# A cross-attention and expert-attention block on one core: another order of the users of a shared PSUM bank and of the transfers in the first stage

## The chip, the cores and the metric

One core of one Trainium2 chip runs the whole program. The metric is the device time of one execution in microseconds; the number of a kernel is the median of its runs.

## What is computed

Sixteen batches of 112 tokens with 256 features pass through two blocks with residuals. The change touches only the first one, cross-attention with 16 heads of 16 features over a context of 375 tokens per batch:

```
x = x + cross(layernorm(x), ctx, tau, delta)       # q, k, v, softmax, output projection
x = x + ffn(layernorm(x))                          # 8 heads, 8 experts, top 2
cross: q = xn @ Wq.T + bq; k = ctx @ Wk.T + bk; v = ctx @ Wv.T + bv
       p = softmax((q k^T * tau + delta) / sqrt(16)); out = (p v) @ Wo.T + bo
```

## The kernel before

The program has three stages, each a block with a hand-written instruction stream per engine: `cross_block` (about the first 425 us), `attend_block`, and a last one with the expert products. Engines meet by semaphores alone, so each engine runs its stream strictly in order and a wait holds everything that stands behind it.

`cross_block` is software-pipelined over the batches. Every engine runs `step(b)` for b from -2 to 17, and a step is cut into 12 units, u = 0 to 11. In step b three or four batches are worked on at once:

- batch b + 3: its context and its input are loaded; ScalarE rounds the context (`c_high`), GpSimd takes the rest (`c_low`, into `a_cl`), VectorE takes the input's statistics and norm;
- batch b + 2: TensorE makes k in two halves (`k_project(b + 2, 0)` at u = 0, which waits for `c_low`, and half 1 at u = 3), q (`x_transpose`, `q_project`) and v; ScalarE and VectorE split k (`k_high`, `k_low`) and q; SyncE stacks them for all heads in `a_kst` and `a_qst` with 4 transfers for each half of k (`stack_k`) and 6 for q (`stack_q`);
- batch b + 1: scores over all keys (`scores`), whose row maxima (`maximum`, eight groups at the units in `S_AT`) are transposed in two halves (`max_transpose`, `max_high`, `max_low`) and brought into `a_qst` by `maxima`;
- batch b: the transposed scores (`scores_t`, twelve units), exponentials and the products with v (`weighted`);
- batch b - 1: division (`attended`), `attention_transpose`, `output_project`, `residual_sum` (x1 = output + x + bias, its statistics), norm `x2_norm`; x1 lies in the same buffer `a_xb` into which `load_residual` brings x and on which GpSimd's `residual` adds the bias;
- batch b - 2: `x2_transpose`, split (`x2_high`, `x2_low`), store.

PSUM bank 4 is shared by six users of a step: the transposes of x, of the attention and of x2, the q projection, and the two transposes of maxima. Each waits by a semaphore until the last reader of the user before is done. So the order of the six is written in two places: in the `step` functions and in these waits.

GpSimd's stream of step b is q_low(b + 2), residual(b - 1), v_split(b) (two passes over a slice of the expert weights), inverse_root(b + 3), inverse_root2(b - 1), c_low(b + 3). SyncE issues some 24 transfers a step, one after the other:

```
if has(b + 2): stack_k(b + 2, 1); stack_q(b + 2)
if has(b - 1): store_x1(b - 1)
if has(b + 1): maxima(b + 1, 0)
if has(b):     load_residual(b)      # waits for x2 and the x1 store of b - 1
```

Of the kernel before, what the change touches and what calls it, by code (L numbers as in the profile page):

```python
# [105 lines left out]
def cross_block(nc, t, dr):  # L106
# [5 lines left out]
    with ExitStack() as ctx:  # L112
# [57 lines left out]
        def has(b):  # L170
            return 0 <= b < B

        @block.sync
        def _(sp):
# [67 lines left out]
            def step(b):  # L242
                if has(b + 1):
                    load_values(b + 1)
                if has(b + 3):
                    load_ctx(b + 3)
                    load_x(b + 3)
                if has(b):
                    maxima(b, 1)
                if has(b + 2):  # L250
                    stack_k(b + 2, 0)
                if has(b - 2):
                    store_x2(b - 2)
                if has(b + 2):
                    stack_k(b + 2, 1)
                    stack_q(b + 2)
                if has(b - 1):
                    store_x1(b - 1)
                if has(b + 1):
                    maxima(b + 1, 0)  # L260
                if has(b):
                    load_residual(b)

            load_ctx(0)
            sp.dma_start(flat(w_full["wk"]), dr["wk"]).then_inc(s["wk_in"], 16)
# [18 lines left out]
        @block.gpsimd  # L284
        def _(pool):
            g = nc.gpsimd

            def c_low(b):
                pool.wait_ge(s["c_hi"], b + 1)
                g.tensor_tensor(cl[:], cst[:], ch[:].bitcast(F32), ALU.subtract).then_inc(s["c_lo"], 1)  # L290

            def inverse_root(b):
                pool.wait_ge(s["ve"], b + 1)
                g.tensor_tensor(rstd[:], ve[:], half_pow[0:S, :], ALU.pow).then_inc(s["rstd"], 1)

            def q_low(b):
                pool.wait_ge(s["q_hi"], b + 1)
                if b:
                    pool.wait_ge(s["q_in"], 96 * b)
                g.tensor_tensor(ql[:], qf[:], qh[:].bitcast(F32), ALU.subtract).then_inc(s["q_lo"], 1)  # L300

            def residual(b):
                pool.wait_ge(s["xb_in"], 16 * b + 16)
                if b == 0:
                    pool.wait_ge(s["small_in"], 96)
                g.tensor_tensor(xb[:], xb[:], bo[0:S, :], ALU.add).then_inc(s["xb"], 1)

            def v_split(b):
                pool.wait_ge(s["vst_in"], 16 * b + 16)
                hi = t["v_hi"][:, :, b * VCH:b * VCH + VCH]  # L310
                lo = t["v_lo"][:, :, b * VCH:b * VCH + VCH]
                full = t["v_full"][:, :, b * VCH:b * VCH + VCH]
                g.tensor_copy(hi, full).then_inc(s["v_hi"], 1)
                pool.wait_ge(s["v_hi"], b + 1)

                g.tensor_tensor(pool_tick[:], half_pow[:], half_pow[:], ALU.add)
                g.tensor_tensor(lo, full, hi.bitcast(F32), ALU.subtract).then_inc(s["v_lo"], 1)

            def inverse_root2(b):
                pool.wait_ge(s["ve2"], b + 1)  # L320
                g.tensor_tensor(rstd2[:], ve2[:], half_pow[0:S, :], ALU.pow).then_inc(s["rstd2"], 1)

            def clear(i):
                g.memset(kst[i][:].bitcast(F32), 0.0).then_inc(s[f"zeros{i}"], 1)
                g.memset(qst[i][:].bitcast(F32), 0.0).then_inc(s[f"zeros{i}"], 1)

            g.memset(half_pow[:], -0.5).then_inc(s["consts"], 1)
            g.memset(vf[0][:], 1.0).then_inc(s["v_ones"], 1)
            pool.wait_ge(s["consts"], 1)
            c_low(0)  # L330
            inverse_root(0)
            clear(1)
            q_low(0)
            g.memset(vf[1][:], 1.0).then_inc(s["v_ones"], 1)
            g.memset(vf[2][:], 1.0).then_inc(s["v_ones"], 1)
            c_low(1)
            inverse_root(1)
            clear(2)
            q_low(1)
            c_low(2)  # L340
            inverse_root(2)
            for b in range(B + 1):
                if has(b + 2):
                    q_low(b + 2)
                if has(b - 1):
                    residual(b - 1)
                if has(b):
                    v_split(b)
                if has(b + 3):
                    inverse_root(b + 3)  # L350
                if has(b - 1):
                    inverse_root2(b - 1)
                if has(b + 3):
                    c_low(b + 3)

        @block.scalar
        def _(act):
# [57 lines left out]
            def step(b):  # L415
                for u in range(UN):
# [3 lines left out]
                        max_high(b, 1)  # L420
                    if u == 0 and has(b + 2):
                        k_high(b + 2, 0)
                    if u == 0 and has(b - 2):
                        x2_high(b - 2)
                    if u == 1 and has(b + 2):
                        x_copy(b + 2)
                    if u == 2 and has(b - 1):
                        weighted_copy(b - 1)
                    if u == 4 and has(b + 2):
                        q_high(b + 2)  # L430
                    if u == 4 and has(b + 2):
                        k_high(b + 2, 1)
                    if u == 6 and has(b - 1):
                        attention_copy(b - 1)
                    if u == 9 and has(b + 1):
                        max_high(b + 1, 0)
                    if u == 9 and has(b + 3):
                        c_high(b + 3)

# [11 lines left out]
        def _(dve):  # L451
# [93 lines left out]
            def step(b):  # L545
                for u in range(UN):
                    if u == 0 and has(b):
                        max_low(b, 1)
                    if u == 0 and has(b + 2):
                        k_low(b + 2, 0)  # L550
                    if u == 0 and has(b - 2):
                        x2_low(b - 2)
                    if u in S_AT and has(b + 1):
                        maximum(b + 1, S_AT.index(u))
                    if u == 3 and has(b + 2):
                        q_scaled(b + 2)
                    if u == 4 and has(b - 1):
                        attended(b - 1)
                    if u == 4 and has(b + 2):
                        k_low(b + 2, 1)  # L560
                    if u == 5 and has(b + 3):
                        stats(b + 3)
                    if u == 7 and has(b + 2):
                        values(b + 2, 0)
                    if u == 7 and has(b - 1):
                        residual_sum(b - 1)
                    if u == 9 and has(b + 2):
                        values(b + 2, 1)
                    if u == 9 and has(b + 1):
                        max_low(b + 1, 0)  # L570
                    if u == 10 and has(b - 1):
                        x2_norm(b - 1)
                    if u == 10 and has(b + 3):
                        norm(b + 3)

# [21 lines left out]
        def _(pe):  # L597
# [15 lines left out]

            def x_transpose(b):
                pe.wait_ge(s["xn"], b + 1)
                if has(b - 4):
                    pe.wait_ge(s["x2_lo"], b - 3)
                if has(b - 2):
                    pe.wait_ge(s["m_lo"], 2 * (b - 2) + 2)
                elif b:  # L620
# [51 lines left out]

            def max_transpose(b, n):
                pe.wait_ge(s["mxd"], 2 * b + n + 1)
                if n:
                    pe.wait_ge(s["m_lo"], 2 * b + 1)
                elif has(b - 2):
                    pe.wait_ge(s["at"], b - 1)
                elif b:
                    pe.wait_ge(s["m_lo"], 2 * b)  # L680
                else:
                    pe.wait_ge(s["qf"], 4)
                nc.tensor.transpose(PS[0:4 * QUAD, 4, KD * S + n * S:KD * S + n * S + S], nmd[:, n].rearrange("p a j i -> p (a j i)"), ident[0:S, 0:S]).then_inc(s["mT"], 1)

            def scores_t(b, u):
# [35 lines left out]

            def attention_transpose(b):
                pe.wait_ge(s["af"], b + 1)
                if has(b + 3):
                    pe.wait_ge(s["qf"], 2 * (b + 3) + 2)
                elif b:
                    pe.wait_ge(s["x2_lo"], b)
                transposed(af).then_inc(s["aT"], 1)
# [10 lines left out]
            def x2_transpose(b):  # L739
                pe.wait_ge(s["x2"], b + 1)  # L740
                pe.wait_ge(s["at"], b + 1)
                if has(b + 2):
                    pe.wait_ge(s["m_lo"], 2 * (b + 2) + 2)
                transposed(x2).then_inc(s["x2T"], 1)

            def step(b):
                for u in range(UN):
# [3 lines left out]
                        max_transpose(b, 1)  # L751
                    if u == 0 and has(b + 2):
                        k_project(b + 2, 0)
                    if u == 0 and has(b - 2):
                        x2_transpose(b - 2)
                    if u in S_AT and has(b + 1):
                        scores(b + 1, S_AT.index(u))
                    if u == 1 and has(b - 1):
# [6 lines left out]
                        k_project(b + 2, 1)  # L765
                    if u == 3 and has(b - 1):
                        weighted_transpose(b - 1)
                    if u == 5 and has(b - 1):
                        attention_transpose(b - 1)
                    if u == 6 and has(b + 2):  # L770
                        v_project(b + 2, 0)
                        v_project(b + 2, 1)
                    if u == 6 and has(b - 1):
                        output_project(b - 1)
                    if u == 7 and has(b):
                        weighted(b, 0)
                    if u == 8 and has(b + 1):
                        max_transpose(b + 1, 0)
                    if u == 8 and has(b + 2):
                        v_project(b + 2, 2)  # L780

            for b in range(-2, B + 2):
                step(b)
# [864 lines left out]
```

## Time and profile before

| | |
|---|---|
| median of 3 runs | 1284.37 us (1282.78 to 1288.71) |
| the profiled execution | 1277.01 us, span 1275.2 us |
| mean granted TensorE clock | 0.942 |
| busy, share of the span | PE 88%, PEld 76%, DVE 72%, ACT 36%, POOL 15% |
| first stage | about 0 to 425 us |

PE is TensorE's matmul, PEld its weight load, DVE VectorE, ACT ScalarE, POOL GpSimd, SP SyncE (SPq and POOLq are their sequencers). An L number is a line of the kernel before. A granted clock of 1.0 is 2.4 GHz and 0.5 is 1.2 GHz. A row of the timeline gives the start in us, the duration in us, engine, line, operation, what it writes and reads, and in brackets the idle time of the engine before it and what ended it.

### The profile page before, as it was taken

Reading aid. Unit: us, or ns where it says so; the run is one execution under the profiler, and the core shown is the slowest. Engines: PE = TensorE matmul, PEld = TensorE weight load, DVE = VectorE, ACT = ScalarE, POOL = GpSimd, SP = SyncE. Lnnn points to the kernel's source line nnn. Section 1 sums busy time; section 2 is a strip of 40 time slices with the busy share of each in tenths; the row PEclk is TensorE's granted clock in tenths of the full one; section 3 lists DMA queues with packets and bytes.
Section 4 is the critical chain, followed back from the end, with each engine's and each line's share of the span. In section 5 each row is a group of like instructions: output and inputs, shape, how many; then the busy total and the mean of one; then the engine's idle time right before and its main releaser. Section 6 shows DMA issues by size and latency. Waiting matters only on the chain. (4 is left out here: it accounts for less than half of the span.)

```text
span 1275.2 us, 21925 instructions
## 1 busy us (share of the span) xinstructions
PE 1120.0 (88%) x7682; PEld 964.8 (76%) x7682; DVE 919.8 (72%) x2016; ACT 458.4 (36%) x1128; POOL 194.3 (15%) x177
## 2 busy tenths in 40 slices
PE   3678878877877599999999999998969999999998
PEld 2567767766665477788888889998967888888887
DVE  4666666656653478978968865666558898898896
ACT  1244444434433132332222222434444344444343
POOL 4232322322321120000000002334312000000000
PEclk9799889978877799999999999999979999999999
DMA  6677667766750530110100013557666656766663
GB/s 123 125 116 142 115 122 129 122 129 111 121 100 19 163 109 25 41 41 26 54 25 24 31 32 110 150 151 203 170 209 211 222 197 220 229 221 206 217 203 107
DMA packets 169911, 161.63 MB, mean 127 GB/s; under 512 B 61132, under 2 KB 162208, under 8 KB 169824
## 3 DMA queue, kind: packets, MB, share of 16 engines
q1 hardware_dynamic: 169824, 160.50, 48.7%
q8 instruction: 52, 0.85, 0.3%
q14 instruction: 35, 0.29, 0.1%
HBM read 113.71 MB, written 22.53 MB: 107 GB/s over the span
## 5 line engine op out<-in xcount | busy, mean ns | idle before, releaser
L1523 PE MATMUL ps<-c_ow,c_wh 128*128 (+1 forms) x896 | 319.3, 401 | 12.8 <-DVE c_wl L1478 12.8
L1524 PE MATMUL ps<-c_ow,c_wl 128*128 (+1 forms) x896 | 252.4, 282 | 0.0
L1135 DVE SCALAR_TENSOR_TENSOR b_acc<-ps,b_gate,b_acc 128x128 f32<-128x128 f32 x672 | 184.6, 343 | 55.0 <-ACT b_acc L1020 54.1
L1523 PEld LDWEIGHTS ps<-c_ow,c_wh 128*128 128x128 f32 x896 | 170.1, 190 | 56.2 <-issue 11.5
L1462 ACT CAST c_wh<-ps 128x512 fp32r<-128x512 f32 x224 | 131.4, 587 | 192.9 <-DVE ps L1484 148.9
L1265 PE MATMUL ps<-v_hi,b_x2r 128*128 128x512 f32 x560 | 184.0, 399 | 2.6 <-DVE b_acc L1135 2.6
L538 DVE TENSOR_REDUCE a_nm<-ps 112x2 f32<-112x750 f32 x128 | 120.0, 937 | 76.3 <-PE ps L669 74.3
L1524 PEld LDWEIGHTS ps<-c_ow,c_wl 128*128 128x128 f32 x896 | 170.9, 191 | 0.0
L1484 DVE TENSOR_TENSOR ps<-c_cx,c_gb 128x512 f32<-128x512 f32 x224 | 153.9, 710 | 20.0 <-DMA c_gb<-gscr 13.0
L1478 DVE TENSOR_TENSOR c_wl<-ps,c_wh 128x512 fp32r<-128x512 f32 x224 | 153.8, 687 | 20.0 <-ACT c_wh L1462 11.1
L413 ACT ACTIVATE a_pf<-ps 125x448 f32<-125x448 f32 x192 | 102.3, 541 | 170.8 <-PE ps L694 170.3
L1020 ACT ACTIVATE b_acc<-ps,b_gate 128x128 f32<-128x128 f32 x224 | 80.6, 369 | 230.9 <-PE ps L1265 205.6
L694 PE MATMUL ps<-a_qst,a_kst 128*125 128x224 f32 x384 | 90.8, 329 | 45.6 <-DMA a_qst<-a_mx 45.1
L1265 PEld LDWEIGHTS ps<-v_hi,b_x2r 128*128 128x128 f32 x560 | 106.1, 189 | 29.0 <-DVE b_acc L1135 3.4
L1265 PE MATMUL ps<-v_lo,b_x2r 128*128 128x512 f32 x280 | 111.3, 397 | 0.0
L1265 PE MATMUL ps<-b_late_hi,b_x2r 128*128 128x512 f32 x336 | 110.5, 396 | 0.0
L694 PEld LDWEIGHTS ps<-a_qst,a_kst 128*125 128x125 f32 x384 | 66.3, 210 | 54.1 <-issue 46.5
L957 POOL TENSOR_TENSOR b_att<-b_att,b_rden 112x896 f32<-112x896 f32 x16 | 26.9, 1684 | 405.0 <-DVE b_rden L1163 405.0
L1282 PE MATMUL ps<-b_x2a,b_qk_hi 128*128 128x224 f32 x512 | 87.7, 275 | 0.0
L669 PE MATMUL ps<-a_kst,a_qst 114*112 114x376 f32 x256 | 73.8, 372 | 12.6 <-DVE a_nm L538 10.4
L1282 PE MATMUL ps<-b_x2a,b_qk_lo 128*128 128x224 f32 x256 | 72.6, 283 | 8.9 <-DVE b_qk L1157 8.9
L1282 PEld LDWEIGHTS ps<-b_x2a,b_qk_hi 128*128 128x128 f32 x512 | 78.0, 193 | 0.0
(155 smaller groups left out, 1709.7 us busy)
## 6 DMA issues: line engine op xcount, KB each, us to landing
c_gb<-gscr SPq DMA_DIRECT2D x56, 1024.0 KB, 5.1
a_kst<-a_kh SPq DMA_DIRECT2D x64, 188.0 KB
c_ow_full<-in_ow SPq DMA_DIRECT2D x8, 1024.0 KB, 7.3
vscr<-b_acc SPq DMA_DIRECT2D x14, 512.0 KB, 2.6
b_vb<-vscr SPq DMA_DIRECT2D x16, 448.0 KB, 4.4
cscr<-b_cs SPq DMA_DIRECT2D x32, 224.0 KB, 2.4
c_cx<-cscr SPq DMA_DIRECT2D x7, 1024.0 KB, 5.9
a_cst<-in_ctxT SPq DMA_DIRECT2D x16, 376.0 KB, 4.1
```

What stands on the lines that cost most here:

```text
L413: a.activation(pf[n % RING][:], PS[0:KC, 2 + n % 2, 0:4 * S], ACT.Exp).then_inc(s["p"], 1)
L538: v.tensor_reduce(nm[:, n, :, g % QUAD], PS[0:S, 0:2, 0:SK], AX.X, ALU.max, negate=True).then_inc(s["mx"], 1)
L694: m = mm(PS[0:KC, 2 + n % 2, j * 2 * S:(j + 1) * 2 * S], kst[b % 3][:, i, KC * c:KC * c + KC], qst[b % 3][:, i], start=True, stop=True)
L1020: a.activation(acc[i % 2][:, half, h], PS[:, bank(i, n), 0:P], ACT.Copy, scale=gate[:, H * (i - GROUPS[group(i)][0]) + h, e:e + 1]).then_i ...
L1135: v.scalar_tensor_tensor(out=acc[i % 2][:, half, h], in0=PS[:, bank(i, n), k * P:(k + 1) * P], scalar=gate[:, H * (i - GROUPS[group(i)][0] ...
L1265: m = mm(PS[:, bank(i, n)], x2r[:, i % X2_RING, l, k], expert_columns(r, k, h, half * 512), start=(c == 0), stop=(c == 5))
L1282: ins = mm(PS[:, m % 2, 2 * j * S:2 * (j + 1) * S], l[:, k, c], x2a[p % 2][:, r, k], start=(n == 0), stop=(n == 5))
L1462: a.copy(wh[q][:], w[q]).then_inc(s["w_hi"], 1)
L1478: v.tensor_tensor(wl[q][:], w[q], wh[q][:].bitcast(F32), ALU.subtract).then_inc(s["w_lo"], 1)
L1484: v.tensor_tensor(w[q], spread(cx[slot][:, h], 1, 2), gb[odd][:, 2 * q:2 * q + 2], ALU.mult).then_inc(s["w"], 1)
L1523: mm(PS[:, 4 + 2 * slot + i], wh[q][:, e, r], ow[:, he], start=(first and e == 0), stop=False, skip_group_check=True)
L1524: m = mm(PS[:, 4 + 2 * slot + i, 0:D], wl[q][:, e, r], ow[:, he, 0], start=False, stop=False, skip_group_check=True)
```

## The change

In each step of the first stage:

- Bank 4. Before: max_transpose(b, 1), x2_transpose(b - 2) at u 0; x_transpose(b + 2) u 1; q_project(b + 2) u 2; attention_transpose(b - 1) u 5; max_transpose(b + 1, 0) u 8. After: max_transpose(b, 1) u 0; x_transpose(b + 2) u 1; q_project(b + 2) u 2; x2_transpose(b - 2) u 3; max_transpose(b + 1, 0) u 6; attention_transpose(b - 1) u 7. The waits follow.
- output_project(b - 1) goes from u 6 to u 8, residual_sum(b - 1) from u 7 to u 9, x2_norm(b - 1) from u 10 to u 1 of the next step, k_low(b + 2, 1) ahead of attended(b - 1).
- SyncE: stack_k(b + 2, 1) and stack_q(b + 2) ahead of store_x2(b - 2); then the residual load, which is now that of b - 1 (before: that of b); then maxima(b + 1, 0); store_x1(b - 1) last.
- GpSimd: c_low(b + 3) ahead of inverse_root2(b - 1). residual(b - 1) keeps its place.

```diff
 # SyncE, step(b)
                 if has(b + 2):
                     stack_k(b + 2, 0)
+                    stack_k(b + 2, 1)
+                    stack_q(b + 2)
                 if has(b - 2):
                     store_x2(b - 2)
-                if has(b + 2):
-                    stack_k(b + 2, 1)
-                    stack_q(b + 2)
+                if has(b - 1):
+                    load_residual(b - 1)
+                if has(b + 1):
+                    maxima(b + 1, 0)
                 if has(b - 1):
                     store_x1(b - 1)
-                if has(b + 1):
-                    maxima(b + 1, 0)
-                if has(b):
-                    load_residual(b)
 # GpSimd
                     inverse_root(b + 3)
+                if has(b + 3):
+                    c_low(b + 3)
                 if has(b - 1):
                     inverse_root2(b - 1)
-                if has(b + 3):
-                    c_low(b + 3)
 # VectorE, step(b)
-                    if u == 0 and has(b - 2):
-                        x2_low(b - 2)
                     if u in S_AT and has(b + 1):
                         maximum(b + 1, S_AT.index(u))
+                    if u == 1 and has(b - 2):
+                        x2_norm(b - 2)
                     if u == 3 and has(b + 2):
                         q_scaled(b + 2)
+                    if u == 4 and has(b + 2):
+                        k_low(b + 2, 1)
                     if u == 4 and has(b - 1):
                         attended(b - 1)
-                    if u == 4 and has(b + 2):
-                        k_low(b + 2, 1)
+                    if u == 4 and has(b - 2):
+                        x2_low(b - 2)
...
-                    if u == 7 and has(b - 1):
+                    if u == 9 and has(b - 1):
                         residual_sum(b - 1)
...
-                    if u == 10 and has(b - 1):
-                        x2_norm(b - 1)
 # TensorE: the waits on bank 4
             def max_transpose(b, n):
                 pe.wait_ge(s["mxd"], 2 * b + n + 1)
-                if n:
+                if n and has(b - 2):
+                    pe.wait_ge(s["at"], b - 1)
+                elif n:
                     pe.wait_ge(s["m_lo"], 2 * b + 1)
-                elif has(b - 2):
-                    pe.wait_ge(s["at"], b - 1)
...
+                elif has(b - 3):
+                    pe.wait_ge(s["x2_lo"], b - 2)
...
             def attention_transpose(b):
                 pe.wait_ge(s["af"], b + 1)
-                if has(b + 3):
-                    pe.wait_ge(s["qf"], 2 * (b + 3) + 2)
+                if has(b + 2):
+                    pe.wait_ge(s["m_lo"], 2 * (b + 2) + 1)
...
             def x2_transpose(b):
                 pe.wait_ge(s["x2"], b + 1)
                 pe.wait_ge(s["at"], b + 1)
-                if has(b + 2):
+                if has(b + 4):
+                    pe.wait_ge(s["qf"], 2 * (b + 4) + 2)
+                elif has(b + 2):
                     pe.wait_ge(s["m_lo"], 2 * (b + 2) + 2)
```

SyncE's queue in the middle of the stage, before (from the second half of k in one step to the loads of the next; a_kst<-a_k is stack_k, a_qst<-a_q stack_q, x1scr the x1 store, a_qst<-a_mx the maxima, a_xb<-in_x the residual load):

```order
L221 DMA a_qst<-a_qh 16x8x112 [waits a_q_lo,a_q_hi]
L221 DMA a_qst<-a_qh 16x8x112
L221 DMA a_qst<-a_ql 16x8x112
L221 DMA a_qst<-a_qh 16x8x112 x2
L221 DMA a_qst<-a_ql 16x8x112
L237 DMA x1scr<-a_xb 112x256 [waits a_x1]
L227 DMA a_qst<-a_mx 2x4x112 [waits a_m_lo]
L227 DMA a_qst<-a_mx 2x4x112
L189 DMA a_xb<-in_x 112x256 [waits a_x1_out,a_x2]
L240 DMA v_lo_full<-in_vw 128x2x320
```

and after, the same stretch:

```order
L221 DMA a_qst<-a_qh 16x8x112 [waits a_q_lo,a_q_hi]
L221 DMA a_qst<-a_qh 16x8x112
L221 DMA a_qst<-a_ql 16x8x112
L221 DMA a_qst<-a_qh 16x8x112 x2
L221 DMA a_qst<-a_ql 16x8x112
L233 DMA x2scr<-a_x2s 128x448 [waits a_x2_lo,a_x2_hi]
L189 DMA a_xb<-in_x 112x256 [waits a_x1_out,a_x2]
L227 DMA a_qst<-a_mx 2x4x112 [waits a_m_lo]
L227 DMA a_qst<-a_mx 2x4x112
L237 DMA x1scr<-a_xb 112x256 [waits a_x1]
L240 DMA v_lo_full<-in_vw 128x2x320
```

The residual load and the x2 store now stand between q's stack and the maxima, and the x1 store behind them. Before, the load at the end of step b is that of batch b, added on in step b + 1; now it is that of b - 1, added on in this same step b.

GpSimd's stream of one step after the change (a_ql is q_low, a_xb residual, v_hi and v_lo v_split, the a_rstd at L293 inverse_root, a_cl c_low, the a_rstd at L320 inverse_root2):

```order
L299 TENSOR_TENSOR a_ql<-a_qf,a_qh 128x224 [waits a_q_in,a_q_hi]
L305 TENSOR_TENSOR a_xb<-a_xb,a_bo 112x256 [waits a_xb_in]
L312 CAST v_hi<-v_lo_full 128x2x320 [waits a_vst_in]
L315 TENSOR_TENSOR a_pool_tick<-a_half_pow 128x1 [waits a_v_hi]
L316 TENSOR_TENSOR v_lo<-v_lo_full,v_hi 128x2x320
L293 TENSOR_TENSOR a_rstd<-a_ve,a_half_pow 112x1 [waits a_ve]
L289 TENSOR_TENSOR a_cl<-a_cst,a_ch 128x752 [waits a_c_hi]
L320 TENSOR_TENSOR a_rstd<-a_ve,a_half_pow 112x1 [waits a_ve2]
```

Only the last two rows have changed places; residual stands second, as before, ahead of both passes over the weights and of c_low.

## Rows read from the trace of the kernel before

**Rows 1.** Windows view: the middle of the first stage, all engines, granted clock, DMA share
```profile
96.80:353.30 256.50, 203.16 (x2093) 178.21 (x2092) 164.17 (x352) 104.89 (x242) 71.86 (x88) 0.88 0.68 124
```
**Rows 2.** Waits view of PE, 96.8 to 353.3 us: total, times, longest
```profile
PE ps L694 <- DMA a_qst<-a_mx: 32.1, 12, 3.4
PE ps L611 <- DVE a_af L511: 19.2, 11, 1.7
```
**Rows 3.** Timeline of PE: first product of k of batches 3, 4, 8, 10, 15
```profile
74.69 0.65 PE L605 MATMUL ps<-a_ch,a_wk_lo 128*128 128x376 f32 x1
...
96.83 0.42 PE L605 MATMUL ps<-a_ch,a_wk_lo 128*128 128x376 f32 x1
...
188.52 0.66 PE L605 MATMUL ps<-a_ch,a_wk_lo 128*128 128x376 f32 x1
...
233.91 0.45 PE L694 MATMUL ps<-a_qst,a_kst 128*125 128x224 f32 x2 [2.29 <-DMA a_qst<-a_mx]
...
234.22 0.42 PE L605 MATMUL ps<-a_ch,a_wk_lo 128*128 128x376 f32 x1
...
353.30 0.66 PE L605 MATMUL ps<-a_ch,a_wk_lo 128*128 128x376 f32 x1
```
**Rows 4.** Timeline of DVE: second half of k of batches 4, 8 and 10
```profile
106.78 0.60 DVE L471 SCALAR_TENSOR_TENSOR a_kl<-ps,a_bk,a_kh 128x376 fp32r<-128x376 f32 x1
...
200.82 0.60 DVE L471 SCALAR_TENSOR_TENSOR a_kl<-ps,a_bk,a_kh 128x376 fp32r<-128x376 f32 x1
...
244.91 0.26 DVE L509 RECIPROCAL a_rs<-ps 112x16 f32<-112x16 f32 x1
...
245.20 0.42 DVE L511 TENSOR_TENSOR a_af<-ps,a_rs 112x256 f32<-112x256 f32 x1
...
245.54 0.60 DVE L471 SCALAR_TENSOR_TENSOR a_kl<-ps,a_bk,a_kh 128x376 fp32r<-128x376 f32 x1
```
**Rows 5.** Timeline of SyncE's queue in two steps: start, time to issue
```profile
223.78 0.55 SPq L203 DMA_DIRECT2D a_kst<-a_kh  x1
...
230.05 0.60 SPq L221 DMA_DIRECT2D a_qst<-a_ql  x1
230.70 0.58 SPq L237 DMA_DIRECT2D x1scr<-a_xb  x1
231.32 1.35 SPq L227 DMA_DIRECT2D a_qst<-a_mx  x2
...
240.27 0.35 SPq L233 DMA_DIRECT2D x2scr<-a_x2s  x1
246.17 0.55 SPq L203 DMA_DIRECT2D a_kst<-a_kh  x1
...
251.77 1.94 SPq L221 DMA_DIRECT2D a_qst<-a_ql  x1
```
**Rows 6.** Source view of L189 (residual load) and L221 (q's stack)
```profile
L189 SPq DMA_DIRECT2D a_xb<-in_x x16: 317/338/397, 72.3 to 413.7; - x16
...
DMA to landing us min/median/max: 1.9/2.0/2.3
...
L221 SPq DMA_DIRECT2D a_qst<-a_ql x32: 575/599/1950, 28.1 to 371.7; - x32
...
DMA to landing us min/median/max: 2.2/4.1/5.2
```
**Rows 7.** Timeline of POOL over one step
```profile
222.53 0.73 POOL L306 TENSOR_TENSOR a_xb<-a_xb,a_bo 112x256 f32<-112x256 f32 x1
...
225.67 0.55 POOL L294 TENSOR_TENSOR a_rstd<-a_ve,a_half_pow 112x1 f32<-112x1 f32 x1
...
231.68 1.77 POOL L290 TENSOR_TENSOR a_cl<-a_cst,a_ch 128x752 fp32r<-128x752 f32 x1 [1.16 <-ACT a_ch L364]
```
**Rows 8.** Windows view: just after a step's first product of k
```profile
235.00:238.60 3.60, 3.60 (x44) 2.69 (x47) 2.12 (x4) 1.41 (x4) 0.00 (x0) 0.53 0.79 256
```
**Rows 9.** Timeline of PE: the start of step 15
```profile
398.58 0.45 PE L694 MATMUL ps<-a_qst,a_kst 128*125 128x224 f32 x2 [2.07 <-DMA a_qst<-a_mx]
```

More of the change, by code:

```diff
@@ L422, in step @@
                         k_high(b + 2, 0)
-                    if u == 0 and has(b - 2):
-                        x2_high(b - 2)
                     if u == 1 and has(b + 2):
@@ L430, in step @@
                         q_high(b + 2)
-                    if u == 4 and has(b + 2):
                         k_high(b + 2, 1)
-                    if u == 6 and has(b - 1):
+                    if u == 4 and has(b - 2):
+                        x2_high(b - 2)
+                    if u == 6 and has(b + 1):
+                        max_high(b + 1, 0)
+                    if u == 7 and has(b - 1):
                         attention_copy(b - 1)
-                    if u == 9 and has(b + 1):
-                        max_high(b + 1, 0)
                     if u == 9 and has(b + 3):
@@ L550, in step @@
                         k_low(b + 2, 0)
-                    if u == 0 and has(b - 2):
-                        x2_low(b - 2)
                     if u in S_AT and has(b + 1):
                         maximum(b + 1, S_AT.index(u))
+                    if u == 1 and has(b - 2):
+                        x2_norm(b - 2)
                     if u == 3 and has(b + 2):
                         q_scaled(b + 2)
+                    if u == 4 and has(b + 2):
+                        k_low(b + 2, 1)
                     if u == 4 and has(b - 1):
                         attended(b - 1)
-                    if u == 4 and has(b + 2):
-                        k_low(b + 2, 1)
+                    if u == 4 and has(b - 2):
+                        x2_low(b - 2)
                     if u == 5 and has(b + 3):
                         stats(b + 3)
-                    if u == 7 and has(b + 2):
+                    if u == 6 and has(b + 2):
                         values(b + 2, 0)
-                    if u == 7 and has(b - 1):
-                        residual_sum(b - 1)
[L567 to L570, printed above, removed]
-                    if u == 10 and has(b - 1):
-                        x2_norm(b - 1)
+                    if u == 6 and has(b + 1):
+                        max_low(b + 1, 0)
+                    if u == 8 and has(b + 2):
+                        values(b + 2, 1)
+                    if u == 9 and has(b - 1):
+                        residual_sum(b - 1)
                     if u == 10 and has(b + 3):
@@ L615, in x_transpose @@
                 pe.wait_ge(s["xn"], b + 1)
-                if has(b - 4):
-                    pe.wait_ge(s["x2_lo"], b - 3)
                 if has(b - 2):
@@ L674, in max_transpose @@
                 pe.wait_ge(s["mxd"], 2 * b + n + 1)
-                if n:
+                if n and has(b - 2):
+                    pe.wait_ge(s["at"], b - 1)
+                elif n:
                     pe.wait_ge(s["m_lo"], 2 * b + 1)
-                elif has(b - 2):
-                    pe.wait_ge(s["at"], b - 1)
[L679 to L682, printed above, removed]
+                elif has(b - 3):
+                    pe.wait_ge(s["x2_lo"], b - 2)
+                elif has(b + 1):
+                    pe.wait_ge(s["qf"], 2 * (b + 1) + 2)
                 nc.tensor.transpose(PS[0:4 * QUAD, 4, KD * S + n * S:KD * S + n * S + S], nmd[:, n].rearrange("p a j i -> p (a j i)"), ident[0:S, 0:S]).then_inc(s["mT"], 1)
@@ L753, in step @@
                         k_project(b + 2, 0)
-                    if u == 0 and has(b - 2):
-                        x2_transpose(b - 2)
                     if u in S_AT and has(b + 1):
@@ L767, in step @@
                         weighted_transpose(b - 1)
-                    if u == 5 and has(b - 1):
-                        attention_transpose(b - 1)
+                    if u == 3 and has(b - 2):
+                        x2_transpose(b - 2)
                     if u == 6 and has(b + 2):
@@ L772, in step @@
                         v_project(b + 2, 1)
-                    if u == 6 and has(b - 1):
-                        output_project(b - 1)
+                    if u == 6 and has(b + 1):
+                        max_transpose(b + 1, 0)
                     if u == 7 and has(b):
                         weighted(b, 0)
-                    if u == 8 and has(b + 1):
-                        max_transpose(b + 1, 0)
+                    if u == 7 and has(b - 1):
+                        attention_transpose(b - 1)
                     if u == 8 and has(b + 2):
                         v_project(b + 2, 2)
+                    if u == 8 and has(b - 1):
+                        output_project(b - 1)
             for b in range(-2, B + 2):
```

## The prediction

> **What bounds the kernel now.** Only the first stage changes, so I read its windows first. In the middle of it [rows 1] PE is busy 203 of 256.5 us and no engine is full: it is a pipeline that runs at the length of some loop. The distance between two steps is (353.30 - 74.69) / 12 = 23.2 us, from the first product of k of batch 3 to that of batch 15 [rows 3]. The waits view says what PE waits for [rows 2]: 12 times for the maxima to land (32.1 us, 2.7 each) and 11 times for the divided attention (19.2 us, 1.74 each). Together they are 4.4 us of a step, and the change rearranges both.
>
> The timeline shows the loop that these waits belong to. From k's first product to the end of the second half of k's split is 245.54 + 0.60 - 234.22 = 11.9 us [rows 3, 4]; over the twelve steps it goes from 10.55 (106.78 + 0.60 - 96.83) to 12.90 (200.82 + 0.60 - 188.52), mean 12.2. SyncE has been waiting for it and starts at once (245.54 + 0.60 = 246.14, first issue at 246.17 [rows 5]). Ten issues follow, from 223.78 to 230.65 in one step, 6.9 us, and from 246.17 to 253.71 in the next, 7.5 us [rows 5]; over the steps 6.2 to 8.0, and I take 6.9. Then comes the x1 store (0.6), then the maxima at 231.32, and PE starts the next step's first transposed scores at 233.91, 2.6 us later; k's product follows at 234.22 [rows 3]. The loop is 12.2 + 6.9 + 0.65 + 2.6 + 0.3 = 22.7, near the measured 23.2. So **SyncE's queue behind the second half of k closes the loop**, and whatever is put behind the q stack decides.
>
> GpSimd is not in this loop. The residual that it adds in a step was loaded at the end of the step before and has long landed; c_low ends at 231.68 + 1.77 = 233.45 [rows 7], 0.8 us before PE wants it.
>
> **The change part by part.**
>
> 1. *attention_transpose moved from u 5 to u 7.* The 1.74 us wait of PE goes [rows 2]. But it lies behind the scores from which the second half of k is released, outside the part of the loop that PE sets: PE is ahead by that much and waits for the next thing. Worth nothing to the loop.
>
> 2. *k_low(b + 2, 1) ahead of the division.* The division's two instructions start at 244.91 and the split at 245.54 [rows 4], so the split starts about 0.55 us earlier, on the loop: 12.2 becomes 11.7. x2_transpose leaves u 0 (it costs PE some 0.3 us and a short wait for the bank) and returns at u 3, ahead of the same scores, where it waits for q_scaled: about 0.6. These two cancel; the bounds are 0.5 less and 0.5 more. x2_norm's 0.4 us at u 1 falls in VectorE's waits for scores and x2_low's 0.4 us at u 4 is behind the split; neither costs. If VectorE had no wait there, a step would be 0.4 longer.
>
> 3. *SyncE.* The ten issues stay 6.9. Behind them now stand the x2 store (0.35 [rows 5]) and the load of the residual (0.34 [rows 6]) in place of the x1 store (0.6): the maxima go out 0.1 later. That maxima are ready two units sooner gives nothing, since SyncE reaches them no sooner.
>
> 4. *The residual load, the step that decides.* It is now the load of batch b - 1, issued at the end of step b, and residual(b - 1) stands second in GpSimd's stream of step b. **Everything behind it on GpSimd waits for that landing**: both passes over the weights, inverse_root(b + 3) and c_low(b + 3), for which k_project(b + 3, 0) waits as the first large work of the next step. Moving c_low ahead of inverse_root2 doesn't help; it stays behind residual. On VectorE residual_sum at u 9 waits too, and behind it the last maximum and norm(b + 3).
>
> When does the load land? It is issued 0.45 after the q stack (the x2 store 0.35 and gaps). Alone it lands in 2.0 [rows 6]. Here six stack transfers are in flight ahead of it: the last of them lands 4.1 after its own issue [rows 6], and the load is issued about 1.05 after that one. If it lands just behind that one, this is 3.1. The bounds are 2.0 and 5.2 - 1.05 = 4.2; I take 3.1, since the place in the queue is that of the crowded case.
>
> From the start of residual to the end of inverse_root is 225.67 + 0.55 - 222.53 = 3.7, and c_low is 1.77 [rows 7]: 5.5. ScalarE's half, which c_low also needs, comes much earlier. The landing and the release of PE cost some 0.05 each.
>
> The new loop: 11.7 + 6.9 + 0.45 + 3.1 + 5.5 + 0.1 = **27.8 us**. VectorE's branch of it is shorter: residual (0.7), sum and statistics (1.25), last maximum (0.9), copy (0.2) end about 3.1 after the landing, before c_low. So 27.8 - 23.2 = 4.6 us a step, for the twelve distances from batch 3 to 15: **+55 us**.
>
> 5. *The ends.* Step 13 has no c_low any more but still the load behind the stack, and its last maximum waits for it: +2. Steps 14 and 15 have no stacks: there the load is early, and the waits for the attention (1.74) and for the maxima (2.07 at 398.58 [rows 9]) go: about -5. In step 16 x2_transpose(14) comes later, ahead of the last attention: +1. Together -2, between -6 and +3. Nothing changes in the later stages.
>
> The sum: 1277.0 of the profiled execution + 55 - 2 = 1330. The median shown is 7.4 above that execution, so I forecast 1337.
>
> On landing times, the Trainium skill ("DMA: Bandwidth & Descriptors", section "Anatomy of one DMA") gives a DMA a fixed cost of about 2.0 us and bytes / 436 GB/s; for these 115 KB that makes an estimate of 2.3 us, and by it a step would be 27.0. The trace agrees for a load alone (2.0) but not for transfers issued in a row (4.1), which is why the sum takes 3.1.
>
> **The rivals.**
>
> *The load lands as if alone.* The x1 store, which is behind the q stack now, keeps SyncE's queue no busier than the load will. If the landing takes 2.0 and the split comes at the short end (11.2), the loop is 11.2 + 6.9 + 0.45 + 2.0 + 5.6 = 26.2: 12 x 3.0 - 2 = +34, 1318. For it: rows 6 for L189. Against: all those loads were issued with the queue nearly empty.
>
> *PE's clock stays low for longer.* Just after a step's first product the granted clock is 0.53, 1.2 GHz for nearly all of it, though PE is busy without a gap [rows 8]; PE had waited 2.3 us before [rows 3]. Now it would wait some 7 us a step. If as much again of the stretch to the split runs at 1.2 GHz, about 3 us of work takes half as long again: +1.5 a step, +18, 1355. Against: the clock can fall and come back while PE waits, and then costs no more than now. On this the Trainium skill ("TensorE: Matmul & The Clock Gate", section "HAM oscillation") says that idle gaps throttle the array and that the products after them run cold; the trace agrees that it happens once a step.
>
> *Faster: the load is not on the path.* If GpSimd got the residual early enough, the loop would be that of the maxima with the shorter split: 11.7 + 6.9 + 0.8 + 2.6 + 0.3 = 22.3, or 0.9 less a step, and with the ends 12 x -0.9 - 2 = -13: 1271. It decides once the load lands 4.6 us sooner than in my sum. For it speaks only that both waits of rows 2 are addressed; against it the program's own order, in which the load cannot be issued before the ten stack issues, nor they before the split. With every term at its low end (10.0, 6.2, 0.45, 2.0, 5.6) the loop is still 24.3, 1.1 longer than now. Only a term that I have overlooked could turn this.
>
> *No effect.* It needs the loop's loss to be just the ends' gain: less than 1 us a step.
>
> **How the numbers follow.** Forecast 0.72, landing as if alone 0.12, low clock 0.10, faster 0.04, no effect 0.02. All low ends give 12 x 1.1 - 6 = +7, all high ends (12.9, 8.0, 0.45, 4.2, 5.6 = 31.2) +96; but a mean over twelve steps lies at neither. I take 1.6 us a step to both sides, 19 us, which also takes in the two slower rivals: 1316 to 1357. Faster by over 0.5% (about what a measurement of this kernel can tell from no change) 0.04, within it 0.02, slower 0.94.
>
> **What would show it.** In the profile after: a step of about 27.8 us; PE waiting before k's first product (L605 then) for POOL's a_cl, 12 times, about 2.4 us each behind a shorter wait for the last maximum; POOL's a_xb waiting for the landing of a_xb, 12 times and some 11 us each; the wait for a_af gone; landings of the residual load near 3.1. I am wrong if POOL starts residual soon after q_low, if k's first product still follows the landing of the maxima, or if a step is under 24 us.

## The result

The changed kernel takes 1331.3 us (median of 4 runs, 1327.19 to 1335.44) against 1283.6 us before; the ratio is 1.0379, with a 95% interval of 1.0343 to 1.0416. The forecast was 1337, between 1316 and 1357. The profiled execution took 1329.72 us with a span of 1327.9 us: 52.7 more than that of before, where the sum had +53. The medians differ by 47.7 only, since the profiled execution of before (1277.01) was faster than each of its four timed runs (1279.72 to 1288.71).

The waits of PE from 96 to 409 us (twelve steps), in the waits view of the kernel after; the columns are total, times, longest:

```profile
PE ps L690 <- DMA a_qst<-a_mx: 32.1, 12, 3.2
PE ps L679 <- DVE a_nmd L541: 26.6, 12, 2.4
PE ps L603 <- POOL a_cl L289: 21.4, 12, 1.8
```

The change addresses both waits of [rows 2]. The one for the divided attention has gone. The one for the maxima is as long as it was, and behind it PE now waits for the last maximum and then for c_low: 6.7 us a step in all, against 4.4. The same view for POOL and DVE:

```profile
POOL a_xb L305 <- DMA a_xb<-in_x: 130.2, 12, 11.4
```

```profile
DVE a_xb L514 <- POOL a_xb L305: 54.1, 12, 5.0
```

GpSimd stands still for 10.9 us a step until the residual has landed, and VectorE for 4.5 us until it is added. One turn of the loop, in the timeline of the kernel after, by engine (PE, with the first product of k of batches 3, 10, 11 and 15):

```profile
76.44 0.44 PE L603 MATMUL ps<-a_ch,a_wk_lo 128*128 128x376 f32 x1
...
267.77 0.68 PE L603 MATMUL ps<-a_ch,a_wk_lo 128*128 128x376 f32 x1 [1.78 <-POOL a_cl L289]
...
295.21 0.68 PE L603 MATMUL ps<-a_ch,a_wk_lo 128*128 128x376 f32 x1 [1.79 <-POOL a_cl L289]
...
407.94 0.68 PE L603 MATMUL ps<-a_ch,a_wk_lo 128*128 128x376 f32 x1 [1.78 <-POOL a_cl L289]
```

VectorE, SyncE and GpSimd in that step:

```profile
278.85 0.60 DVE L469 SCALAR_TENSOR_TENSOR a_kl<-ps,a_bk,a_kh 128x376 fp32r<-128x376 f32 x1
```

```profile
279.47 0.55 SPq L203 DMA_DIRECT2D a_kst<-a_kh  x1
...
285.08 0.60 SPq L221 DMA_DIRECT2D a_qst<-a_ql  x1
285.77 1.61 SPq L233 DMA_DIRECT2D x2scr<-a_x2s  x1
287.49 0.37 SPq L189 DMA_DIRECT2D a_xb<-in_x  x1
287.91 1.37 SPq L227 DMA_DIRECT2D a_qst<-a_mx  x2
291.04 0.33 SPq L237 DMA_DIRECT2D x1scr<-a_xb  x1
```

```profile
289.76 0.72 POOL L305 TENSOR_TENSOR a_xb<-a_xb,a_bo 112x256 f32<-112x256 f32 x1 [10.86 <-DMA a_xb<-in_x]
...
292.87 0.55 POOL L293 TENSOR_TENSOR a_rstd<-a_ve,a_half_pow 112x1 f32<-112x1 f32 x1
293.39 1.76 POOL L289 TENSOR_TENSOR a_cl<-a_cst,a_ch 128x752 fp32r<-128x752 f32 x1
```

Read from 267.77 on: the split ends at 279.45, SyncE issues until 285.68, the residual load goes out at 287.49, GpSimd starts with it at 289.76, c_low ends at 293.39 + 1.76 = 295.15, and PE starts k's first product of the next batch at 295.21. That is 27.4 us. On average a turn takes (407.94 - 76.44) / 12 = 27.6 us, against 23.2 before [rows 3]. Read in the same way in all twelve turns, the parts are on average 11.9 us to the end of the split, 6.5 for the issues, 1.0 until the load goes out, 2.8 until GpSimd starts and 5.4 until c_low ends; PE starts 0.06 later. The source view of the load in the kernel after gives its landing:

```profile
L189 SPq DMA_DIRECT2D a_xb<-in_x x16: 348/367/1584, 94.7 to 468.4; - x16
...
DMA to landing us min/median/max: 2.1/2.5/3.8
```

### The profile page after: what moved, and what is told of

It reads as the page before. It is cut to its first block and busy times, and to the rows that moved or that the text cites. A ratio compares the mean times of both kernels' runs of the same rounds, so it can differ in the third digit from the quotient of the medians.

```text
span 1327.9 us, 21925 instructions
## 1 busy us (share of the span) xinstructions
PE 1137.1 (86%) x7682; PEld 965.9 (73%) x7682; DVE 925.8 (70%) x2016; ACT 460.9 (35%) x1128; POOL 194.3 (15%) x177
## 5 line engine op out<-in xcount | busy, mean ns | idle before, releaser
L1521 PEld LDWEIGHTS ps<-c_ow,c_wh 128*128 128x128 f32 x896 | 169.9, 190 | 55.4 <-issue 10.9
L690 PE MATMUL ps<-a_qst,a_kst 128*125 128x224 f32 x384 | 87.9, 320 | 46.8 <-DMA a_qst<-a_mx 43.7
```

Source lines behind the costliest of these rows:

```text
L690: m = mm(PS[0:KC, 2 + n % 2, j * 2 * S:(j + 1) * 2 * S], kst[b % 3][:, i, KC * c:KC * c + KC], qst[b % 3][:, i], start=True, stop=True)
L1521: mm(PS[:, 4 + 2 * slot + i], wh[q][:, e, r], ow[:, he], start=(first and e == 0), stop=False, skip_group_check=True)
```

## The experiments

All are compared with the kernel before on the same chip. "Step" is the distance from k's first product of batch 3 to that of batch 15, divided by 12, read from the timeline as above.

**1. The load alone, moved early.** From the changed kernel:

```diff
                     stack_k(b + 2, 0)
-                    stack_k(b + 2, 1)
-                    stack_q(b + 2)
+                if has(b - 1):
+                    load_residual(b - 1)
+                if has(b + 2):
+                    stack_k(b + 2, 1)
+                    stack_q(b + 2)
                 if has(b - 2):
                     store_x2(b - 2)
-                if has(b - 1):
-                    load_residual(b - 1)
```

> The changed kernel with one move: SyncE issues the residual load of b - 1 behind the first half of k's stack, ahead of the second half and of q's stack. Theory (the late load, and GpSimd's stream behind it, sets the step): the wait of GpSimd for the landing goes, k's first product waits for the maxima again, a step takes 21.8 to 23.0 us instead of 27.6, and the time is 1260 to 1285, about 50 to 65 below the changed kernel. Rival (the new order of bank 4, or the later residual_sum and norm on VectorE, costs the time): the step stays above 26 us and the time above 1315.

Measured: 1256.1 us, ratio to before 0.978 (0.9725 to 0.9838); step (333.71 - 74.87) / 12 = 21.6. PE still waits for the maxima, but no longer for c_low or the last maximum (waits view, 96 to 340 us, twelve steps):

```profile
PE ps L691 <- DMA a_qst<-a_mx: 27.5, 12, 2.7
PE ps L666 <- DVE a_nm L537: 8.5, 22, 0.5
```

So moving one transfer takes away all of the loss, and what is then left of the change is a gain of about 2%. Step and time both lie just under the ranges stated (21.8 to 23.0, 1260 to 1285). Experiment 5 shows where that comes from. The early load takes longer to land, 5.0 us in the median (source view of L189), and GpSimd waits 23.0 us for it in the whole stage, but nothing of this reaches PE.

**2. GpSimd's order alone.** From the changed kernel, load still late:

```diff
-                if has(b - 1):
-                    residual(b - 1)
                 if has(b):
                     v_split(b)
 ...
                 if has(b + 3):
                     c_low(b + 3)
+                if has(b - 1):
+                    residual(b - 1)
```

> The changed kernel with one move: GpSimd adds the bias to the residual behind c_low instead of ahead of the weights' passes; the load stays late. Theory: c_low leaves the loop, and what is next is VectorE's branch from the same landing (residual 0.7, sum and statistics 1.25, last maximum 0.9, copy 0.2, its transpose 0.3), so a step takes 24.8 to 25.4 us and the time is about 1301 (1294 to 1308). Rival 1 (only GpSimd's stream counts): back to 1284 or below. Rival 2 (GpSimd's order has no part in it, the late load or the bank order alone): 1331 as the changed kernel.

Measured: 1310.1 us, ratio 1.021 (1.0146 to 1.0271); step (385.49 - 77.78) / 12 = 25.6. The start of step 13 in its timeline of PE:

```profile
385.39 0.35 PE L679 MATMUL ps<-ident,a_nmd 112*16 112x112 f32 x1 [2.16 <-DVE a_nmd L541]
385.49 0.65 PE L603 MATMUL ps<-a_ch,a_wk_lo 128*128 128x376 f32 x1
```

PE waits for the last maximum, and k's product follows it without a wait: VectorE's branch from the same landing is what is next, as stated. The step is 0.2 above the range given and the time 2 us. With GpSimd's order changed, 21 of the 48 us of loss go; the other 27 stay as long as the load is late.

**3. The late load alone, in the kernel before.**

```diff
                     stack_q(b + 2)
+                if has(b - 1):
+                    load_residual(b - 1)
                 if has(b - 1):
                     store_x1(b - 1)
                 if has(b + 1):
                     maxima(b + 1, 0)
-                if has(b):
-                    load_residual(b)
```

> The kernel before with one part of the change alone: the residual load of b - 1 is issued in step b behind q's stack; nothing of bank 4 and of the units is moved. Theory: slower than before and somewhat slower than the changed kernel, since residual_sum still stands at unit 7 and holds the last two maxima, and c_low still stands behind inverse_root2: a step of 28 to 29 us, 12 x 5.4 = +65, about 1349 (1335 to 1362). Rival (the bank order is guilty): 1284, as before.

Measured: 1353.5 us, ratio 1.053 (1.0468 to 1.0591); step (420.76 - 75.52) / 12 = 28.8. Both are in the range stated. Nothing of bank 4 was touched, and the loss is larger than the change's. Its waits view of PE, 96 to 421 us, twelve steps:

```profile
PE ps L669 <- DVE a_nm L538: 75.3, 12, 6.7
PE ps L694 <- DMA a_qst<-a_mx: 21.1, 12, 1.8
PE ps L611 <- DVE a_af L511: 19.2, 11, 1.7
```

With residual_sum at unit 7 the scores behind it wait 6.3 us a step for VectorE, and PE never waits for c_low. So the late load costs as much here, but by VectorE's branch and not by GpSimd's.

**4. The split ahead of the division alone, in the kernel before.**

```diff
+                    if u == 4 and has(b + 2):
+                        k_low(b + 2, 1)
                     if u == 4 and has(b - 1):
                         attended(b - 1)
-                    if u == 4 and has(b + 2):
-                        k_low(b + 2, 1)
```

> The kernel before with one part of the change alone: VectorE splits the second half of k ahead of the division of the attention. Theory (the loop before is k's second half, SyncE's ten issues, the maxima's landing): the split starts 0.55 us sooner in each step and the step is shorter by that, 12 to 13 x 0.5 = -6, 1277 to 1279, although the division and with it PE's wait for it come 0.6 later. Rival (PE's wait for the divided attention is on the loop): +0.6 a step, +7.

Measured: 1290.1 us, ratio 1.0036 (1.0006 to 1.0065); step (361.07 - 76.43) / 12 = 23.7, 0.5 more than before. The theory missed; the sign and the size are the rival's. The timeline of one step shows why nothing was gained (PE, SyncE, VectorE):

```profile
230.42 0.41 PE L611 MATMUL ps<-ident,a_af 112*128 112x112 f32 x2 [2.24 <-DVE a_af L511]
```

```profile
235.80 0.60 SPq L221 DMA_DIRECT2D a_qst<-a_ql  x1
236.44 0.58 SPq L237 DMA_DIRECT2D x1scr<-a_xb  x1
238.45 1.35 SPq L227 DMA_DIRECT2D a_qst<-a_mx  x2
```

```profile
238.11 0.31 DVE L478 SCALAR_TENSOR_TENSOR a_mx<-a_mr,a_keep_hi,ps 16x112 fp32r<-16x112 f32 x1
```

SyncE has issued the x1 store by 237.02 and then stands still until the maxima are split at 238.42. It does so in all twelve steps, for 0.5 to 1.8 us. In the kernel before, the x1 store's issue and the split of the maxima end within 1.1 us of each other in every step, the issue last in eight of them and the split in four. So the maxima's transfer waits there for two things that come about together: SyncE's ten issues, and PE's and VectorE's own way to the split of the maxima. Sooner issues alone give nothing.

The loss of 0.5 is mostly one of the clock. In the windows view step by step, ten of the twelve steps here have a granted clock of 0.86 and take 23.9 us. The kernel before has six steps at 0.85 or 0.86, which take 23.9 us on average (23.4 to 24.6); its others, at 0.87 to 1.00, take 21.7 to 23.3. That the later division is what lowers the clock is not shown.

**5. The division first again, in the version of experiment 1.**

```diff
-                    if u == 4 and has(b + 2):
-                        k_low(b + 2, 1)
                     if u == 4 and has(b - 1):
                         attended(b - 1)
+                    if u == 4 and has(b + 2):
+                        k_low(b + 2, 1)
```

> The version with the early load, but VectorE divides the attention ahead of the second half of k's split, as in the kernel before. In the kernel before this order made no loss. Theory: here PE no longer waits for the division, so the split's 0.6 us are on SyncE's loop in full: a step of 22.2 instead of 21.6, +7, about 1263. Rival (the split's time is off the loop in either order): 1256.

Measured: 1271.7 us, ratio 0.991 (0.9879 to 0.9935); step (354.88 - 78.31) / 12 = 23.0. The split is on the loop here, but its price is 1.5 us a step instead of 0.6, and the time is above both that were stated (1263 and 1256). The four combinations, step in us:

| | division first | split first |
|---|---|---|
| units and SyncE's order of before | 23.2 (before) | 23.7 (experiment 4) |
| new units and order, load early | 23.0 (experiment 5) | 21.6 (experiment 1) |

Neither part alone shortens the step by more than 0.2; together they take 1.6 off. Only 0.6 of it can be the split's own time. Two steps of each of the last two versions show where the rest is: in the windows view, with the split of k's second half from VectorE's timeline, first experiment 5:

```profile
148.72:170.93 22.21, 17.26 (x194) 14.54 (x191) 15.02 (x32) 9.54 (x22) 6.55 (x8) 1.00 0.70 128
158.94 0.60 DVE L470 SCALAR_TENSOR_TENSOR a_kl<-ps,a_bk,a_kh 128x376 fp32r<-128x376 f32 x1
193.83:217.04 23.21, 18.73 (x194) 15.66 (x191) 15.02 (x32) 9.54 (x22) 6.49 (x8) 0.93 0.70 123
```

and then experiment 1:

```profile
182.91:204.39 21.48, 17.35 (x194) 14.52 (x191) 15.01 (x32) 9.54 (x22) 6.64 (x9) 1.00 0.76 133
192.49 0.60 DVE L470 SCALAR_TENSOR_TENSOR a_kl<-ps,a_bk,a_kh 128x376 fp32r<-128x376 f32 x1
204.39:226.70 22.31, 18.81 (x194) 15.71 (x191) 15.01 (x32) 9.54 (x22) 6.43 (x8) 0.92 0.80 131
```

At a granted clock of 1.00, which is 2.4 GHz throughout, the split ends 158.94 + 0.60 - 148.72 = 10.8 us after k's first product in experiment 5 and 192.49 + 0.60 - 182.91 = 10.2 in experiment 1: the 0.6 of the split and no more. In the steps at 0.92 or 0.93 whose stretch at 1.2 GHz lies ahead of the split, as in the two shown, it is 12.2 to 12.3 and 11.6 to 11.7, again 0.6 apart. The remaining 0.7 of the difference in this part (the means are 12.05 and 10.72) comes from the clock: two of twelve steps are at 1.00 in experiment 5, seven in experiment 1.

The same holds for the table. The kernel before has one step at 1.00, which takes 21.66 us, experiment 4 has none, and the seven of experiment 1 take 21.15 on average. So at the same clock both parts together are worth some 0.5 us a step, as far as that one step can tell, and the other 1.1 comes with the clock. Why the clock stays up when both parts are in is not shown.

**6. GpSimd's chain made longer**, in the changed kernel, with one more operation in v_split:

```diff
+                if b:
+                    pool.wait_ge(s["spare"], b)
+                g.tensor_tensor(spare[:], full[:, 0], full[:, 1], ALU.subtract).then_inc(s["spare"], 1)
                 g.tensor_copy(hi, full).then_inc(s["v_hi"], 1)
 ...
```

> The changed kernel with one more operation of GpSimd between the residual's addition and c_low (a difference of two halves of the weights' slice into a tile that nobody reads, about 0.8 us). Theory (GpSimd's chain from the landing to c_low is on the loop): all of it comes on top of every step, 27.6 becomes 28.4, 12 x 0.8 = +10, about 1341. Rival (VectorE's branch or another wait sets the step): no more than +0.2 a step, 1331 to 1334.

Measured: 1346.9 us, ratio 1.049 (1.0458 to 1.0516); step (422.20 - 76.25) / 12 = 28.8. The operation in its timeline of POOL:

```profile
300.14 0.86 POOL L314 TENSOR_TENSOR a_spare<-v_lo_full 128x320 f32<-128x320 f32 x1
300.95 0.71 POOL L315 CAST v_hi<-v_lo_full 128x640 fp32r<-128x640 f32 x1
```

It pushes what follows by 0.81 us, and the step grows by 1.2; time and step are above what the theory had (1341, 28.4) and far from the rival's. So the chain is on the loop in full. The other 0.4 lies elsewhere on the loop: on average over the twelve turns 0.3 of it between k's first product and the end of the split (12.2 against 11.9), which is PE's work, and 0.1 in SyncE's issues. The granted clock from 100 to 320 us is 0.82, against 0.87 in the changed kernel.

**7 and 8. The maxima ahead of q's stack, or between its halves**, on top of experiment 1:

```diff
                     stack_k(b + 2, 1)
+                if has(b + 1):
+                    maxima(b + 1, 0)
+                if has(b + 2):
                     stack_q(b + 2)
```

> The version with the early load, and SyncE issues maxima(b + 1, 0) between the second half of k's stack and q's stack. With the early load a step is 21.6 us and PE still waits 2.3 us a step for the maxima, which stand behind ten issues. Theory (SyncE's queue closes the loop): that wait goes; the maxima are split about 13.8 us after k's first product, SyncE then spends 1.3 on them and 4.1 on q, which lands 3.5 later, 22.7; PE needs it 1.8 into the next step: a step of about 20.9, 12 x -0.7 = -8, about 1248. Rival (PE and VectorE by themselves set the 21.6): 1256, unchanged.

> The same, with the maxima between the two halves of q's stack. Theory: SyncE has q's first half to issue while the maxima are being split, so nothing stands still: q has landed 21.1 after k's first product, which allows a step of 19.3; PE's own work of about 18 us and its short waits for VectorE then set 19.5 to 20.5, and the time is about 1238 (1228 to 1248). Rival: 1256, unchanged.

In the second, stack_q is called twice, for one half of the heads each, with the maxima between the calls. Measured: 1241.7 us, ratio 0.968 (0.9653 to 0.9713), step (328.15 - 72.89) / 12 = 21.3, for the first; 1245.0 us, ratio 0.972 (0.9693 to 0.9744), step (324.25 - 73.18) / 12 = 20.9, for the second. The two can't be told apart by their times, since the intervals overlap. Both beat both kernels. The first is also clear of experiment 1 (0.9725 to 0.9838); the second's interval overlaps that one. The first was expected at 1248 and a step of 20.9, the second at 1238 and 19.5 to 20.5. The wait for the maxima is gone from the loop; in the first, PE's longest waits over eleven steps are these (waits view, 96 to 330 us):

```profile
PE ps L681 <- DVE a_nmd L543: 10.6, 11, 1.0
PE ps L667 <- DVE a_nm L538: 8.5, 22, 0.5
PE ps L692 <- ACT a_pf L414: 7.4, 11, 0.7
```

No wait is longer than 1.0. Step by step the two are alike: every step at a granted clock of 1.00 takes 20.6 us in either (six of twelve in the first, nine in the second), with PE busy for 17.6 of it in the windows view. The others take 21.2 to 22.2, and the two means differ only by how many of these there are. As both orders of SyncE give the same 20.6, SyncE's queue is no longer what sets the step; that PE's own work and its short waits (together some 2.9 us a step) do is the likely reading, but was not tested by a run.

## Why the prediction was right, and where not

- *The loop through the residual load.* Right, and shown from several sides: taking it away gives back more than the loss (experiment 1), putting the late load alone into the kernel before makes a loss (3, there by VectorE's branch), lengthening GpSimd's chain lengthens the step (6), and taking GpSimd out of it leaves VectorE's branch (2).
- *Its terms.* On average over the twelve turns: to the end of the split 11.9 (11.7 forecast), ten issues 6.5 (6.9), to the load 1.0 (0.45), landing with the release 2.8 (3.15), GpSimd 5.4 (5.5). The whole was 27.6 against 27.8. Each of the first four is off by 0.2 to 0.5, two up and two down, so a part of this closeness is luck.
- *The x2 store at 0.35.* This is where I mis-sized most. I took it from a place in the step where only the four transfers of one half of k stand just ahead of it [rows 5]. Behind all ten it took 0.54 us in eight of the twelve turns and 1.41 to 1.67 in three, of which the turn shown is one. There the load went out 1.8 after the issues instead of 0.45 and landed 2.2 later instead of 3.1. In all three a late issue goes with a short landing (2.1 to 2.3 us to GpSimd's start, against 3.1 to 3.6 in six others): in nine of the twelve turns the time from the end of the issues to GpSimd's start was 3.9 to 4.4, whichever way it was divided. On average it was 3.8, against 3.6 in the sum.
- *Landing.* The Trainium skill ("DMA: Bandwidth & Descriptors", section "Anatomy of one DMA") has its 2.0 us and 436 GB/s for transfers that GpSimd issues; taken over to this load, which SyncE issues, they make an estimate of 2.3 us. The trace of the kernel after has 2.1 to 3.8, median 2.5, so the estimate is near the median and 1.5 under the longest. The sum by it, 27.0, would have been 0.6 too low.
- *Both ways around the loop of before.* The forecast took SyncE's queue as all that closes that loop. From this it had attention_transpose "worth nothing to the loop", and maxima ready two units sooner giving nothing "since SyncE reaches them no sooner". This step was wrong. In the kernel before the split of the maxima comes about together with SyncE's last issue (experiment 4), so an earlier split of k gains nothing unless the maxima come earlier too. Which of the moved units brings that was not tried one by one. It did not touch the forecast, because in the changed kernel the way through the load is some 4 us longer than either.
- *The rival "faster".* With the load off the path I gave 1271 and a step of 22.3; experiment 1 has 1256 and 21.6. The term that was furthest too large is the first: from k's first product to the end of the split it took 10.7 on average and not 11.7, as seven of the twelve steps ran at 2.4 GHz throughout.
- *The clock.* The rival of a longer stretch at 1.2 GHz did not come on the loop. Its price would stand in the first term, which is 11.9 against 11.7 in the sum. In nine of the twelve steps of before k's first product already took 0.65 or 0.66 us, against 0.42 in the other three. The granted clock from 100 to 320 us is 0.87, against 0.88 in [rows 1], though PE waits longer. PE's busy time in a step did grow, from 18.4 to 19.6 us, but the loop goes through PE's work in its first term only, and that did not.
- *The ends.* I had -2. From the first product of batch 15 to the last x2 store, at 475.38, it is 67.4 us, 4.7 less than before (425.40 on SyncE's timeline, less 353.30, is 72.1); the start, up to batch 3, is 1.8 longer (76.44 against 74.69), which I had at nothing. With the 52.9 of the twelve steps the first stage is 50.0 longer. The other 2.7 of the 52.7 lie behind it, where I had no change; the runs of one kernel differ by more than that.
- *From the sum to the forecast.* The sum for the profiled execution was 1330, and it took 1329.72. I added 7.4 for the distance to the median; after the change the median was only 1.6 above the profiled execution. That makes up nearly all of the distance from 1337 to 1331.

## What to carry to other kernels

When a transfer moves behind others in a queue, follow it to the engine that waits for it, and list all that stands behind that wait on that engine: here 5.4 us of GpSimd's work came onto the loop, of which only the first 0.7 needs the data. A load without a late input should be issued ahead of the transfers that close the loop. When two ways around a loop are about equally long, a part that shortens one alone can show nothing or a loss; try the parts together before you drop one. And before you give a difference between two versions to a path, compare steps with the same granted clock.

## What the runs showed of the hardware

In the turn shown above VectorE's norm of the input, on the timeline of the kernel after, runs against GpSimd's c_low:

```profile
293.46 1.85 DVE L465 TENSOR_SCALAR a_xn<-a_xin,a_mv,a_rstd 112x256 f32<-112x256 f32 x1 [0.44 <-POOL a_rstd L293]
```

It took 1.85 us, as in all twelve turns, where the like operation on the same shape (L527, a_x) takes 0.40 in the median of its 16 instances; it ended 0.16 us after c_low. In the kernel before this norm came after c_low had ended and took 0.40. There it was the copy of the maxima that ran beside c_low [rows 7]:

```profile
232.48 1.00 DVE L543 COPY a_nmd<-a_nm 112x16 f32<-112x16 f32 x1
```

It ended 0.03 us after c_low, and took 0.17 in the turn shown of the kernel after, where c_low had not yet begun. In experiment 6 it ran beside GpSimd's second pass over the weights and took 0.92 again. Another operation of VectorE beside GpSimd's work kept its time: the sum into a_xb, one of whose inputs lies in PSUM, took 0.42 while GpSimd passed over the weights, and 0.41 in the kernel before. The norm's delay lies beside c_low, for which PE waits anyway; what it would cost in a step without that wait was not tried.
